# The state's base in a Runge-Kutta chain beside an expert FFN: a part of it made one stage ahead

## The chip, the cores and the metric

The kernel runs on one core of a Trainium2 chip. The metric is the device time of one execution in microseconds (us). Its engines appear in the profile as PE (TensorE's matmuls), PEld (its weight loads), DVE (VectorE), ACT (ScalarE), POOL (GpSimd) and SP (SyncE).

## The reference

`x` is 64 sequences of 64 steps of 512 numbers. First a chain of 64 Runge-Kutta steps runs over the steps, on a state `q` and a slow variable `p` of 64 x 512 each:

```
dq = q - q**3/3 - p + drive + tanh(q) @ coupling.T + bias
dp = 0.08 * (q + 0.7 - 0.8*p)
four stages a step, with increments dt/2, dt/2, dt, and the sum over 6; then clip to +-20
```

The `q` of every step (4096 rows of 512) goes through a shared SiLU FFN (704 hidden) and through the 2 of 8 experts (352 hidden each) that a sigmoid router picks and weights. The result is `x` plus both.

## The kernel before, in words

The state is held transposed, as 128 partitions x 256 elements in fp32 (`q[k]`, `p[k]`), `p` in a scaled form. Two steps make a tile of 128 rows, so there are 32 tiles, each with 8 stages (`i` = 0 to 7; `k = i % 4` is the stage of the Runge-Kutta step, counted from 0). A stage of the chain passes these lines:

- ACT: tanh of the state into PSUM (L608; L605 at the first stage of a step), its fp16 high part `th` (L610), the square over 3 into PSUM (L613, the tile `cube`, which the trace names `tanh`, as they share a bank).
- DVE: the low part of `th` (L810, `tanh_rest`), the cubic (L747), half of the base (L760, which adds `ref`, the state plus the drive, or at k = 3 the weighted sum in `q[1]`), then the whole base (L766, which adds the share of `p`). When TensorE is done the next state is `base` plus its product (L785; at k = 3 L781 and the clip L783).
- PE: 48 matmuls, 32 on the high part (L1047, L1048), then 16 on the low part (L1052).
- POOL: `vel = q - p` (L512); ACT scales it (L618); POOL adds it to `p` (L523). At k = 0 POOL also makes `ref` (L510), at k = 1 it changes `ref` and `drv` (L528, L529), at k = 3 it sums the `p` (L518, L520). The clamp of `p` is DVE's (L804).

Each engine works in the order in which its program is written out, with semaphore waits between engines. The FFN of earlier tiles is interleaved by hand. TensorE does, after the chain's matmuls of stage i: an up projection (L1071) at even stages, and a down projection (L1085) and the transposes of the next hidden tile (L1078) at odd ones. The transposes wait for DVE's `hidden` (L949), which multiplies ACT's SiLU (L633) with the other half. DVE issues `hidden` at stages 1 and 5 behind the new state and `sums`, and at stages 3 and 7 ahead of the new state. ACT issues the SiLU of stages 3 and 7 behind `velocity` (L618). The router's first matmuls (L1063) wait for the low part of the state's rows (L816). From tile 8 on the experts' jobs run too, two per tile, with L949 of stages 5 and 7; from then on POOL adds two results a tile by indirect DMA (L557) and in every second tile scatters rows (L539). Before that, up to stage 61, the engines split the experts' weights into fp16 pairs (L305, L309 on ACT, L319 on DVE, L316 on POOL). Routing is 44 small DVE instructions over two tiles, dealt out by tables between the parts of a stage.

The functions that matter: `base_of` and `next_state`, `sums`, `drive_of` and `tanh_rest` on DVE, `stage` on POOL, `tanh_of` on ACT, `drive_in` on SP (it waits on the semaphore `qsum`).

Of the kernel before, what the change touches and what calls it, by code (L numbers as in the profile page):

```python
# [14 lines left out]
P = 128  # L15
# [12 lines left out]

DT, EPS, ALPHA, BETA, CLAMP = 0.01, 0.08, 0.7, 0.8, 20.0
STEP = [DT / 2, DT / 2, DT, DT / 6]  # L30


SW = 2.0 ** 8
# [138 lines left out]
def build(nc, drive, cond, rows, coupling, bias, gate, gate_bias, up, down, out, xs):  # L172
    with ExitStack() as ctx:
        def sb(name, shape, dt=F32):
            return ctx.enter_context(nc.sbuf_tensor(name, shape, dt))

        def pb(name, shape, dt=F32):
# [2 lines left out]

        arena = sb("arena", [P, (E + 2) * W16 + AHEAD], F16)
        w = arena[:, 0:(E + 2) * W16].rearrange("p (e c) -> p e c", c=W16)
        late = [arena[:, (E + 2) * W16 + i * 2 * N:(E + 2) * W16 + (i + 1) * 2 * N] for i in range(3)]
        cw = sb("cw", [P, 2, NC, N], F16)
        gw = sb("gw", [P, 2, NC, E], F16)
        gb = sb("gb", [P, E])
# [3 lines left out]
        p = [sb(f"p{i}", [P, NC, B]) for i in range(3)]  # L190
        q, p = q + [q[2]], p + [p[2]]
        base = sb("base", [P, NC, B])
        vel = sb("vel", [P, NC, B])
        ref = sb("ref", [P, NC, B])
        th = sb("th", [P, 2, NC, B], F16)
# [5 lines left out]
        io = sb("io", [P, 2, GM, IOW])  # L201
        res = sb("res", [P, N])
        x_t = [late[i].rearrange("p (c t) -> p c t", t=P) for i in range(2)]
        y = [late[2].bitcast(F32), sb("y1", [P, N])]
        ident = sb("ident", [P, P])
        upper = sb("upper", [P, P], F16)
        ones = sb("ones", [P, P], F16)
# [36 lines left out]
                 "tanh_rdy th_rdy tl_rdy sq_rdy rk_mm cubic_rdy base_rdy next_raw q_rdy "  # L244
                 "v_rdy w_rdy p_rdy p0_rdy half_base ref_rdy ref2_rdy z_rdy third_rdy drv_in0 drv_in1 d_rdy "
                 "qsum psum1 psum3 psum3a psum4 qh_rdy qp_rdy "
                 "up_mm sg_rdy h_rdy ht_mm hth_rdy hts_rdy y_mm lg_mm sc_rdy route "
                 "chosen_rdy rank_mm idx_rdy list_rdy list_mm todo_rdy "
# [79 lines left out]
        def _(sp):  # L328
# [18 lines left out]
            def drive_in(pos, st):  # L347

                t = pos.tiles(STEPS, 0, st + STEPS)
                sp.wait_ge(s["qsum"], pos.tiles(3 * STEPS, 0, 3 * st + 2))  # L350
                sp.dma_start(drv[st][:], drive[t]).then_inc(s[f"drv_in{st}"], 16)

            def expert_rows_in(pos, x, row):
# [119 lines left out]
        def _(pool):  # L473
# [30 lines left out]
            def stage(pos, i):  # L504
                k, st = i % STAGES, i // STAGES
                g, t = pos.tiles(GS, 0, i), pos.tiles(STEPS, 0, st)
                pool.wait_ge(s["q_rdy"], g + 1)
                if k == 0:
                    pool.wait_ge(s["d_rdy"], t + 1)
                    tt(ref[:], q[0][:], drv[st][:], ALU.add).then_inc(s["ref_rdy"], 1)  # L510
                p_ready(pool, pos, i)
                tt(vel[:], q[k][:], p[k][:], ALU.subtract).then_inc(s["v_rdy"], 1)  # L512
                if k == 2:

                    pool.wait_ge(s["psum1"], t + 1)
                    pool.wait_ge(s["base_rdy"], g + 1)
                if k == 3:
                    tt(p[1][:], p[1][:], p[3][:], ALU.add).then_inc(s["psum3a"], 1)  # L518
                    pool.wait_ge(s["psum3a"], t + 1)
                    tt(p[1][:], p[1][:], p[0][:], ALU.subtract).then_inc(s["psum3"], 1)  # L520
                else:
                    pool.wait_ge(s["w_rdy"], g + 1)
                    tt(p[k + 1][:], p[0][:], vel[:], ALU.add).then_inc(s["p_rdy"], 1)  # L523
                if k == 1:

                    pool.wait_ge(s["half_base"], g + 1)
                    pool.wait_ge(s["ref_rdy"], t + 1)
                    tt(ref[:], ref[:], drv[st][:], ALU.add).then_inc(s["ref2_rdy"], 1)  # L528
                    tt(drv[st][:], drv[st][:], q[0][:], ALU.subtract).then_inc(s["z_rdy"], 1)  # L529
# [67 lines left out]
        def _(act):  # L597
            def tanh_of(pos, i):

                g = pos.tiles(GS, 0, i)  # L600
                src = q[i % STAGES]
                if i % STAGES == 0 and g:

                    act.wait_ge(s["next_raw"], g // STAGES)
                    act.activation(tanh, base[:], ACT.Tanh).then_inc(s["tanh_rdy"], 1)  # L605
                else:
                    act.wait_ge(s["q_rdy"], g + 1)
                    act.activation(tanh, src[:], ACT.Tanh).then_inc(s["tanh_rdy"], 1)  # L608
                act.wait_ge(s["tanh_rdy"], g + 1)
                act.activation(th[:, 0], tanh, ACT.Copy, scale=ST).then_inc(s["th_rdy"], 1)  # L610
                if i % STAGES == 0:
                    act.wait_ge(s["q_rdy"], g + 1)
                act.activation(cube, src[:], ACT.Square, scale=3.0 ** -0.5).then_inc(s["sq_rdy"], 1)  # L613

            def velocity(pos, i):
                g, k = pos.tiles(GS, 0, i), i % STAGES
# [96 lines left out]
        def _(dve):  # L713
# [15 lines left out]
            def next_tile(pos):  # L729
                return Pos(pos.tile + 1)  # L730
# [7 lines left out]
            def base_of(pos, i, ffn):  # L738

                k, st = i % STAGES, i // STAGES  # L740
                g, t = pos.tiles(GS, 0, i), pos.tiles(STEPS, 0, st)
                if k == 3:
                    dve.wait_ge(s["qsum"], 3 * t + 2)
                    stt(q[1][:], q[3][:], 1.0 / 3.0, q[1][:], ALU.mult, ALU.add).then_inc(s["qsum"], 1)

                dve.wait_ge(s["sq_rdy"], g + 1)
                stt(cube, cube, 1.0, q[k][:], ALU.subtract, ALU.mult).then_inc(s["cubic_rdy"], 1)  # L747
                if i == 0 and ffn:
                    end_of_tile(pos)
                if route_of(pos.tile):  # L750
                    g_route, table = route_of(pos.tile)
                    routing(g_route, table[i][0])
                if k < 2:
                    dve.wait_ge(s["ref_rdy"], t + 1)
                elif k == 2:
                    dve.wait_ge(s["ref2_rdy"], t + 1)
                else:
                    dve.wait_ge(s["qsum"], 3 * t + 3)
                dve.wait_ge(s["cubic_rdy"], g + 1)
                stt(cube, cube, -STEP[k], (q[1] if k == 3 else ref)[:], ALU.mult,  # L760
                    ALU.add).then_inc(s["half_base"], 1)
                if route_of(pos.tile):
                    routing(g_route, table[i][1])
                p_ready(dve, pos, i)
                dve.wait_ge(s["half_base"], g + 1)
                stt(base[:], p[k][:], -STEP[k] / BETA, cube, ALU.mult, ALU.add).then_inc(s["base_rdy"], 1)  # L766
                if k == 2:

                    stt(q[1][:], q[2][:], 2.0, q[1][:], ALU.mult, ALU.add).then_inc(s["qsum"], 1)

            def next_state(pos, i):
                k, st = i % STAGES, i // STAGES
                g, t = pos.tiles(GS, 0, i), pos.tiles(STEPS, 0, st)
                if k == 2:

                    dve.wait_ge(s["v_rdy"], g + 1)
                    dve.wait_ge(s["qsum"], 3 * t + 1)
                dve.wait_ge(s["base_rdy"], g + 1)
                dve.wait_ge(s["rk_mm"], g + 1)
                if k == 3:  # L780
                    stt(base[:], ps_rk[:], STEP[k] / (SW * ST), base[:], ALU.mult, ALU.add).then_inc(s["next_raw"], 1)  # L781
                    dve.wait_ge(s["next_raw"], t + 1)
                    dve.tensor_scalar(q[0][:], base[:], -CLAMP, CLAMP, ALU.max, ALU.min).then_inc(s["q_rdy"], 1)  # L783
                else:
                    stt(q[k + 1][:], ps_rk[:], STEP[k] / (SW * ST), base[:], ALU.mult, ALU.add).then_inc(s["q_rdy"], 1)  # L785

            def sums(pos, i):
# [11 lines left out]
                if k == 3:  # L799
                    dve.wait_ge(s["psum3"], t + 1)  # L800
                    dve.wait_ge(s["w_rdy"], g + 1)
                    stt(p[1][:], p[1][:], 1.0 / 3.0, vel[:], ALU.mult, ALU.add).then_inc(s["psum4"], 1)
                    dve.wait_ge(s["psum4"], t + 1)
                    dve.tensor_scalar(p[0][:], p[1][:], -CLAMP * BETA - ALPHA, CLAMP * BETA - ALPHA, ALU.max,  # L804
                                      ALU.min).then_inc(s["p0_rdy"], 1)

            def tanh_rest(pos, i):

# [151 lines left out]
            def tile_part(pos, chain, ffn, experts, before, more):  # L960
                g, table = route_of(pos.tile) or (0, ROUTE_LAST)
                routed = route_of(pos.tile) is not None
                for i in range(GS):
# [19 lines left out]
                        routing(g, table[i][3])  # L983
                    if chain:
                        sums(pos, i)
                        if i == 0:
                            drive_of(pos, 1)
                        if i == STAGES and more:
                            drive_of(next_tile(pos), 0)
# [26 lines left out]

            dve.wait_ge(s["set_up"], 1)
            drive_of(Pos(0), 0)
            for n in range(TILES + 1):
                if n == 1:  # L1020
                    dve.wait_ge(s["stored"], 16)
                tile_part(Pos(n), n < TILES, n > 0, X_AT[n] > 0,
                          n > 0 and X_AT[n - 1] > 0, n < TILES - 1)
# [239 lines left out]
```

## Time and profile before

| | us |
|---|---|
| three runs: median (lowest, highest) | 1386.59 (1384.61, 1389.38) |
| the profiled execution | 1387.69 |
| its span | 1386.0 |
| PE busy | 1230.2 |
| DVE busy | 1068.4 |
| POOL busy | 838.6 |
| ACT busy | 641.0 |

PE was granted a mean clock of 0.967. Taken from the starts of L781 in the timeline (one at the end of each step), tile 7 ends at 322 us, tile 18 lasts from 688.5 to 724.6 us, tile 19 from 724.6 to 761.7 us, and the last stage of the chain ends at 1199 us. A duration in a row counts from an instruction's start to its end. Starts of DVE's instructions may lie closer than that (L794 at 716.05, L949 at 716.38); where one needs the result of the one in front, they lie further apart (L747 at 717.55, L760 at 718.08).

### The profile page before, as it was taken

How to read it: one execution, taken by the hardware profiler on the slowest of the kernel's cores; microseconds unless marked ns; L12 is line 12 of the kernel's file. 1: busy time of each engine (PE TensorE's matmuls, PEld its weight loads, DVE VectorE, ACT ScalarE, POOL GpSimd, SP SyncE). 2: the span in 40 equal slices, each digit the busy share in tenths (PEclk: the TensorE clock that was granted, in tenths of full speed). 3: DMA queues.
4: the chain of work that ended last, by engine and by line, in shares of the span. 5: the costliest groups of instructions: out<-in, count | busy, mean ns of one | idle time of the engine just before them, and what ended most of it. 6: DMA issues, size and time to landing. Idle time of an engine off the chain costs nothing.

```text
span 1386.0 us, 45976 instructions
## 1 busy us (share of the span) xinstructions
PE 1230.2 (89%) x17700; PEld 879.6 (63%) x17700; DVE 1068.4 (77%) x3018; ACT 641.0 (46%) x1662; POOL 838.6 (61%) x1004
## 2 busy tenths in 40 slices
PE   3676667768999999999999999999999999989996
PEld 3555555555677676767676767677777777645553
DVE  7898898898888897889787888888888888631111
ACT  4655555554444544444444544444544454312221
POOL 5666767676666656665666675766666665542222
PEclk9898888899999999999999999999999999999999
DMA  7332324122433334343434343434344334355554
GB/s 250 128 93 93 116 88 131 36 55 55 79 79 63 79 58 94 52 90 58 86 61 94 63 92 54 94 63 89 68 78 78 72 75 64 85 154 83 86 83 62
DMA packets 172357, 117.19 MB, mean 85 GB/s; under 512 B 136112, under 2 KB 144432, under 8 KB 170864
## 3 DMA queue, kind: packets, MB, share of 16 engines
q1 hardware_dynamic: 156016, 76.16, 24.7%
q0 software_dynamic: 16128, 38.09, 13.7%
q8 instruction: 146, 2.39, 0.7%
q14 instruction: 67, 0.55, 0.1%
HBM read 39.95 MB, written 47.00 MB: 63 GB/s over the span
## 4 chain that ended last, share of the span: by engine, by line
PE 58%; DVE 22%; issue 6%; POOL 6%; ACT 6%; DMA 1%; SPq 0%; POOLq 0%; DVEq 0%
PE ps_g L1071 14%; PE ps_u L1071 14%; PE ps_y L1085 10%; PE ps_rk L1047 6%; PE ps_rk L1052 6%; PE ps_rk L1048 6%; POOL expert_rows L539 2%; DVE tanh L760 2%; DVE th L810 2%; DVE arena L319 2%; PE ps_t L1078 2%; DVE q L785 2%; DVE tanh L747 2%; DVE base L766 2%; ACT th L610 1%
## 5 line engine op out<-in xcount | busy, mean ns | idle before, releaser
L1047 PE MATMUL ps_rk<-th,cw 128*128 128x64 f16 x4096 | 282.3, 195 | 99.2 <-ACT th L610 87.8
L1047 PEld LDWEIGHTS ps_rk<-th,cw 128*128 128x128 f16 x4096 | 262.6, 99 | 118.3 <-ACT th L610 96.2
L1085 PE MATMUL ps_y<-arena,ht 128*128 (+3 forms) x1224 | 293.3, 385 | 1.8 <-DVE ht L953 1.6
L1048 PE MATMUL ps_rk<-th,cw 128*128 128x64 f16 x4096 | 282.0, 195 | 0.0
L1071 PE MATMUL ps_g<-arena 128*128 x864 | 261.2, 315 | 12.5 <-issue 6.3
L512 POOL TENSOR_TENSOR vel<-q,p 128x256 f32<-128x256 f32 x256 | 229.2, 895 | 60.5 <-DVE q L785 44.6
L523 POOL TENSOR_TENSOR p<-p,vel 128x256 f32<-128x256 f32 x192 | 143.7, 748 | 196.3 <-DVE base L766 119.0
L1048 PEld LDWEIGHTS ps_rk<-th,cw 128*128 128x128 f16 x4096 | 257.2, 99 | 6.4
L1071 PE MATMUL ps_u<-arena 128*128 x864 | 261.0, 315 | 0.0
L1071 PE MATMUL ps_g<-arena,qp 128*128 128x352 f16 x768 | 233.8, 317 | 0.0
L1071 PE MATMUL ps_u<-arena,qp 128*128 128x352 f16 x768 | 233.4, 317 | 0.0
L608 ACT ACTIVATE tanh<-q 128x256 f32<-128x256 f32 x193 | 74.8, 387 | 269.5 <-DVE q L785 266.7
L1085 PEld LDWEIGHTS ps_y<-arena,ht 128*128 128x128 f16 (+1 forms) x1224 | 114.0, 99 | 122.4 <-issue 11.0
L1052 PE MATMUL ps_rk<-th,cw 128*128 128x64 f16 x4096 | 168.9, 196 | 9.9 <-DVE th L810 9.7
L618 ACT ACTIVATE vel<-vel 128x256 f32<-128x256 f32 x256 | 106.0, 414 | 153.3 <-POOL vel L512 153.2
L949 DVE SCALAR_TENSOR_TENSOR hid<-ps_u,hid 128x352 f32<-128x352 f32 x136 | 70.4, 518 | 112.6 <-ACT hid L633 112.6
L1052 PEld LDWEIGHTS ps_rk<-th,cw 128*128 128x128 f16 x4096 | 143.0, 100 | 12.6 <-DVE th L810 11.8
L810 DVE SCALAR_TENSOR_TENSOR th<-tanh,th 128x256 f16<-128x256 f32 x256 | 107.1, 418 | 46.3 <-ACT tanh L613 45.1
L633 ACT ACTIVATE hid<-ps_g 128x352 f32<-128x352 f32 x136 | 62.4, 459 | 139.5 <-PE ps_u L1071 139.4
L510 POOL TENSOR_TENSOR ref<-q,drv 128x256 f32<-128x256 f32 x64 | 57.2, 894 | 112.9 <-DVE q L783 106.4
L1071 PEld LDWEIGHTS ps_g<-arena 128*128 128x128 f16 x864 | 85.1, 98 | 56.3 <-issue 15.2
L766 DVE SCALAR_TENSOR_TENSOR base<-p,tanh 128x256 f32<-128x256 f32 x256 | 107.9, 421 | 15.8 <-DVE tanh L760 0.9
(138 smaller groups left out, 2281.0 us busy)
## 6 DMA issues: line engine op xcount, KB each, us to landing
arena<-in_up SPq DMA_DIRECT2D x10, 1408.0 KB, 7.5
result<-res SPq DMA_DIRECT2D x33, 256.0 KB, 2.0
drv<-in_drive SPq DMA_DIRECT2D x64, 128.0 KB, 2.2
res<-in_rows SPq DMA_DIRECT2D x32, 256.0 KB, 3.7
arena<-in_down SPq DMA_DIRECT2D x20, 256.0 KB, 5.1
arena<-in_down SPq DMA_DIRECT2D x10, 192.0 KB, 6.1
arena<-expert_rows SPq DMA_TRANSPOSE x72, 4.1
tok<-expert_rows SPq DMA_DIRECT2D x72, 0.5 KB, 1.8
```

What stands on the lines that cost most here:

```text
L512: tt(vel[:], q[k][:], p[k][:], ALU.subtract).then_inc(s["v_rdy"], 1)
L523: tt(p[k + 1][:], p[0][:], vel[:], ALU.add).then_inc(s["p_rdy"], 1)
L608: act.activation(tanh, src[:], ACT.Tanh).then_inc(s["tanh_rdy"], 1)
L618: act.activation(vel[:], vel[:], ACT.Copy, scale=STEP[k] * EPS * BETA).then_inc(s["w_rdy"], 1)
L766: stt(base[:], p[k][:], -STEP[k] / BETA, cube, ALU.mult, ALU.add).then_inc(s["base_rdy"], 1)
L810: stt(th[:, 1], tanh, ST, th[:, 0], ALU.mult, ALU.subtract).then_inc(s["tl_rdy"], 1)
L949: stt(hid[:], ps_u[:, 0:H], SH / (SW * SX), hid[:], ALU.mult, ALU.mult).then_inc(s["h_rdy"], 1)
L1047: mm(ps_rk[:, o], lo, th[:, 0, k], start=o == k == 0, stop=False)
L1048: mm(ps_rk[:, o], hi, th[:, 0, k], start=False, stop=False)
L1052: last = mm(ps_rk[:, o], cw[:, 0, k, o * P:(o + 1) * P], th[:, 1, k], start=False, stop=o == k == NC - 1)
L1071: last = mm(ps[:, 0:H], x[:, a, k], weights(P, b, (2 * k + half) * H, H), start=k == 0 and a == b, stop=k == NC - 1 and a == 1)
L1085: last = mm(ps_y[:], ht[0:hn, a, k], weights(hn, b, UP + k * N, N), start=first and k == 0 and a == b, stop=final and k == len(HK) - 1 and ...
```

## The change

Per stage, DVE no longer makes the base in two steps behind the cubic. A new function `given_of` makes `given = rest - (step/BETA) * p` for the coming stage, at the end of the stage in front (behind `sums`); `rest` is the scaled drive at k = 0, `ref` at k = 1 and 2, and `q[1]` at k = 3. The share of the state itself goes into the cubic's factor: the square is scaled by step/3 and the cubic is `(cube - (step + own)) * q`, with `own` 1, 0, 0 and 1/3. The base is then `given - cube`. The instruction that added a third of `q[3]` to the sum (L744) goes. POOL waits for `given` where it waited for `base` (k = 2) and for the half base (k = 1). One of the two result buffers `y` moves into the arena to make room for `given`.

```diff
+OWN = [1.0, 0.0, 0.0, 1.0 / 3.0]
...
-        y = [late[2].bitcast(F32), sb("y1", [P, N])]
+        y = [late[2 + i].bitcast(F32) for i in range(2)]
...
-                sp.wait_ge(s["qsum"], pos.tiles(3 * STEPS, 0, 3 * st + 2))
+                sp.wait_ge(s["qsum"], pos.tiles(2 * STEPS, 0, 2 * st + 2))
...
                 if k == 2:

                     pool.wait_ge(s["psum1"], t + 1)
-                    pool.wait_ge(s["base_rdy"], g + 1)
+                    pool.wait_ge(s["given_rdy"], g + 1)
...
                 if k == 1:

-                    pool.wait_ge(s["half_base"], g + 1)
+                    pool.wait_ge(s["given_rdy"], g + 1)
...
-                act.activation(cube, src[:], ACT.Square, scale=3.0 ** -0.5).then_inc(s["sq_rdy"], 1)
+                act.activation(cube, src[:], ACT.Square,
+                               scale=(STEP[i % STAGES] / 3.0) ** 0.5).then_inc(s["sq_rdy"], 1)
...
-                if k == 3:
-                    dve.wait_ge(s["qsum"], 3 * t + 2)
-                    stt(q[1][:], q[3][:], 1.0 / 3.0, q[1][:], ALU.mult, ALU.add).then_inc(s["qsum"], 1)
-
                 dve.wait_ge(s["sq_rdy"], g + 1)
-                stt(cube, cube, 1.0, q[k][:], ALU.subtract, ALU.mult).then_inc(s["cubic_rdy"], 1)
+                stt(cube, cube, STEP[k] + OWN[k], q[k][:], ALU.subtract, ALU.mult).then_inc(s["cubic_rdy"], 1)
...
-                dve.wait_ge(s["cubic_rdy"], g + 1)
-                stt(cube, cube, -STEP[k], (q[1] if k == 3 else ref)[:], ALU.mult,
-                    ALU.add).then_inc(s["half_base"], 1)
                 if route_of(pos.tile):
                     routing(g_route, table[i][1])
-                p_ready(dve, pos, i)
-                dve.wait_ge(s["half_base"], g + 1)
-                stt(base[:], p[k][:], -STEP[k] / BETA, cube, ALU.mult, ALU.add).then_inc(s["base_rdy"], 1)
+                dve.wait_ge(s["cubic_rdy"], g + 1)
+                dve.wait_ge(s["given_rdy"], g + 1)
+                tt(base[:], given[:], cube, ALU.subtract).then_inc(s["base_rdy"], 1)
...
+            def given_of(pos, i):
+
+                k, st = i % STAGES, i // STAGES
+                t = pos.tiles(STEPS, 0, st)
+                p_ready(dve, pos, i)
+                if k == 0:
+                    dve.wait_ge(s["d_rdy"], t + 1)
+                    rest = drv[st]
+                elif k == 3:
+                    dve.wait_ge(s["qsum"], 2 * t + 2)
+                    rest = q[1]
+                else:
+                    dve.wait_ge(s["ref_rdy" if k == 1 else "ref2_rdy"], t + 1)
+                    rest = ref
+                stt(given[:], p[k][:], -STEP[k] / BETA, rest[:], ALU.mult, ALU.add).then_inc(s["given_rdy"], 1)
...
                         sums(pos, i)
+                        if i < GS - 1:
+                            given_of(pos, i + 1)
+                        elif more:
+                            given_of(next_tile(pos), 0)
                         if i == 0:
                             drive_of(pos, 1)
```

## Rows read from the trace of the kernel before

**Rows 1.** Windows: us, busy and count of PE, PEld, DVE, ACT, POOL, clock, DMA, GB/s

```profile
240.00:358.00 118.00, 90.15 (x1512) 68.77 (x1513) 103.92 (x283) 62.33 (x160) 79.19 (x91) 0.91 0.20 52
358.00:1200.00 842.00, 821.88 (x12521) 595.13 (x12520) 715.89 (x2118) 400.55 (x1092) 546.92 (x646) 1.00 0.38 75
```

**Rows 2.** Waits of PE, 358 to 1200 us: total us, times, longest

```profile
PE ps_rk L1047 <- ACT th L610: 12.4, 22, 0.8
PE ps_t L1078 <- DVE hid L949: 7.7, 13, 1.0
```

**Rows 3.** Timeline (start, us, engine, line), tile 18 stage 4, PE; brackets: idle before

```profile
708.57 0.20 PE L1047 MATMUL ps_rk<-th,cw 128*128 128x64 f16 x1 [0.31 <-ACT th L610]
```

**Rows 4.** Timeline, tile 19, end of stage 3 and begin of stage 4

```profile
744.30 0.55 PE L1078 MATMUL ps_t<-ident,hid 128*128 128x128 f32 x3 [0.57 <-DVE hid L949]
...
745.57 0.70 DVE L804 TENSOR_SCALAR p<-p 128x256 f32<-128x256 f32 x1
745.62 0.20 PE L1047 MATMUL ps_rk<-th,cw 128*128 128x64 f16 x1 [0.78 <-ACT th L610]
...
746.20 0.41 DVE L810 SCALAR_TENSOR_TENSOR th<-tanh,th 128x256 f16<-128x256 f32 x1
746.35 0.73 POOL L512 TENSOR_TENSOR vel<-q,p 128x256 f32<-128x256 f32 x1 [0.23 <-DVE p L804]
...
746.66 0.20 PE L1052 MATMUL ps_rk<-th,cw 128*128 128x64 f16 x1
```

**Rows 5.** Timeline, tile 18 stage 5

```profile
716.05 0.42 DVE L794 SCALAR_TENSOR_TENSOR p<-p 128x256 f32<-128x256 f32 x1
...
716.14 0.91 POOL L512 TENSOR_TENSOR vel<-q,p 128x256 f32<-128x256 f32 x1
716.38 0.52 DVE L949 SCALAR_TENSOR_TENSOR hid<-ps_u,hid 128x352 f32<-128x352 f32 x1
...
716.96 0.44 PE L1078 MATMUL ps_t<-ident,hid 128*128 128x128 f32 x2
```

**Rows 6.** Source lines of DVE: count, duration ns min/median/max, first and last start

```profile
L760 DVE SCALAR_TENSOR_TENSOR tanh<-tanh,ref x192: 409/433/433, 12.5 to 1192.4; 128x256 f32<-128x256 f32 x192
L794 DVE SCALAR_TENSOR_TENSOR p<-p x64: 411/601/1374, 17.9 to 1190.3; 128x256 f32<-128x256 f32 x64
L744 DVE SCALAR_TENSOR_TENSOR q<-q x64: 410/418/1510, 23.7 to 1196.1; 128x256 f32<-128x256 f32 x64
```

**Rows 7.** Timeline, tile 0 stage 5, DVE and POOL

```profile
34.99 0.56 DVE L794 SCALAR_TENSOR_TENSOR p<-p 128x256 f32<-128x256 f32 x1
...
35.23 0.91 POOL L512 TENSOR_TENSOR vel<-q,p 128x256 f32<-128x256 f32 x1
35.48 1.41 DVE L319 SCALAR_TENSOR_TENSOR arena<-arena 128x704 f16<-128x704 f32 x1
```

**Rows 8.** Timeline, tile 19 stage 5

```profile
752.81 0.93 DVE L794 SCALAR_TENSOR_TENSOR p<-p 128x256 f32<-128x256 f32 x1
...
753.42 0.90 POOL L529 TENSOR_TENSOR drv<-drv,q 128x256 f32<-128x256 f32 x1
...
753.67 0.51 DVE L949 SCALAR_TENSOR_TENSOR hid<-ps_u,hid 128x352 f32<-128x352 f32 x1
...
754.24 0.55 PE L1078 MATMUL ps_t<-ident,hid 128*128 128x128 f32 x3
```

**Rows 9.** Timeline, tile 18 stage 1, DVE and PE

```profile
698.20 0.52 DVE L949 SCALAR_TENSOR_TENSOR hid<-ps_u,hid 128x352 f32<-128x352 f32 x1
...
699.12 0.49 PE L1078 MATMUL ps_t<-ident,hid 128*128 128x128 f32 x3
```

**Rows 10.** Timeline, tile 19 stage 2, ACT and POOL

```profile
735.70 0.41 ACT L618 ACTIVATE vel<-vel 128x256 f32<-128x256 f32 x1
...
736.84 0.79 POOL L523 TENSOR_TENSOR p<-p,vel 128x256 f32<-128x256 f32 x1 [2.11 <-DVE base L766]
```

**Rows 11.** Timeline, tile 19 stage 0, DVE

```profile
727.03 0.50 DVE L816 SCALAR_TENSOR_TENSOR qp<-q,qp 128x256 f16<-128x256 f32 x1
```

More of the change, by code:

```diff
@@ L182, in build @@
         w = arena[:, 0:(E + 2) * W16].rearrange("p (e c) -> p e c", c=W16)
-        late = [arena[:, (E + 2) * W16 + i * 2 * N:(E + 2) * W16 + (i + 1) * 2 * N] for i in range(3)]
+        late = [arena[:, (E + 2) * W16 + i * 2 * N:(E + 2) * W16 + (i + 1) * 2 * N] for i in range(4)]
         cw = sb("cw", [P, 2, NC, N], F16)
@@ L192, in build @@
         base = sb("base", [P, NC, B])
+        given = sb("given", [P, NC, B])
         vel = sb("vel", [P, NC, B])
@@ L243, in build @@
                  "w_in0 w_in1 w_in2 w_in3 w_in4 w_hi w_lo w_scaled w_lo_pool "
-                 "tanh_rdy th_rdy tl_rdy sq_rdy rk_mm cubic_rdy base_rdy next_raw q_rdy "
-                 "v_rdy w_rdy p_rdy p0_rdy half_base ref_rdy ref2_rdy z_rdy third_rdy drv_in0 drv_in1 d_rdy "
+                 "tanh_rdy th_rdy tl_rdy sq_rdy rk_mm given_rdy cubic_rdy base_rdy next_raw q_rdy "
+                 "v_rdy w_rdy p_rdy p0_rdy ref_rdy ref2_rdy z_rdy third_rdy drv_in0 drv_in1 d_rdy "
                  "qsum psum1 psum3 psum3a psum4 qh_rdy qp_rdy "
@@ L752, in base_of @@
                     routing(g_route, table[i][0])
[L753 to L758, printed above, removed]
-                dve.wait_ge(s["cubic_rdy"], g + 1)
-                stt(cube, cube, -STEP[k], (q[1] if k == 3 else ref)[:], ALU.mult,
-                    ALU.add).then_inc(s["half_base"], 1)
                 if route_of(pos.tile):
                     routing(g_route, table[i][1])
-                p_ready(dve, pos, i)
-                dve.wait_ge(s["half_base"], g + 1)
-                stt(base[:], p[k][:], -STEP[k] / BETA, cube, ALU.mult, ALU.add).then_inc(s["base_rdy"], 1)
+                dve.wait_ge(s["cubic_rdy"], g + 1)
+                dve.wait_ge(s["given_rdy"], g + 1)
+                tt(base[:], given[:], cube, ALU.subtract).then_inc(s["base_rdy"], 1)
                 if k == 2:
@@ L776, in next_state @@
                     dve.wait_ge(s["v_rdy"], g + 1)
-                    dve.wait_ge(s["qsum"], 3 * t + 1)
+                    dve.wait_ge(s["qsum"], 2 * t + 1)
                 dve.wait_ge(s["base_rdy"], g + 1)
@@ L1018, in _ @@
             drive_of(Pos(0), 0)
+            given_of(Pos(0), 0)
             for n in range(TILES + 1):
```

## The prediction

> **What bounds the kernel now.** I read the windows first, then TensorE's waits, the timeline of a pair of tiles, and the spread of single lines. From 358 to 1200 us TensorE works 821.9 of 842 us and DVE 715.9; from 240 to 358 us it is TensorE 90.2 and DVE 103.9 of 118 [rows 1]. So there are two regimes. In the first eight tiles (to 322 us, where the experts' weights are still being split) DVE sets the pace. In the 24 tiles after them TensorE does: all its real waits from 358 to 1200 us are 12.4 us for `th` and 7.7 us for the hidden tile, in 35 places [rows 2]. What DVE saves there can return at most these 20 us. What DVE delivers late to TensorE is paid in full, unless it falls on one of these holes.
>
> The tiles go in pairs, one with the first half of routing ("even"), one with the second ("odd"), 35.8 and 37.1 us long. I read one pair, 688 to 762 us, which stands for the other eleven. Its holes: 0.31 us in the even tile at stage 4 [rows 3], and 0.57 + 0.78 us in the odd tile at stages 3 and 4 [rows 4].
>
> **What the change does to DVE.** Per stage one instruction of about 0.42 us between the square and the new state goes (L760, 409 to 433 ns); the last stage of a step loses L744 too (64 times). L766 becomes a subtraction with the same operands' homes (one in PSUM, one in SBUF); it keeps L760's time. A new instruction, `given`, is issued behind `sums` of the stage before, ahead of `drive_of`, `hidden`, the weight pieces and `tanh_rest`. DVE starts about 0.33 us apart when it needs nothing of the instruction in front (716.05 to 716.38 [rows 5]), about 0.53 when it does (L747 at 717.55, L760 at 718.08). The direct gain is thus 0.2 to 0.53 us a stage behind `tanh_rest` and 0.34 us more a step, against 0.33 us ahead of `tanh_rest`.
>
> The point is where the operands of `given` lie: `p` and `ref` (or `drv`, `q1`), both in SBUF. L760 reads one operand from PSUM and never exceeds 433 ns. L794 and L744 read two from SBUF; their medians are 601 and 418 ns, and they reach 1374 and 1510 ns [rows 6]. Those excesses lie beside a POOL `tensor_tensor`. In tile 0 POOL's `vel` runs from 35.23 to 36.14 us; the DVE piece issued at 35.48 takes 1.41 us (its shortest is 0.88) though it is second in a row: L794 at 34.99 ran, POOL got in behind it, and the piece had to wait until 36.14 [rows 7]. So two such DVE instructions in a row do not hold POOL off. That is just what `given` is behind L794: the next two-SBUF instruction after it, while POOL's `vel` of the new stage is waiting. I price it at wait plus 0.33 us.
>
> The Trainium skill ("SBUF — State Buffer", Who interferes with whom) has this as an exclusive lock: a DVE instruction with two SBUF inputs against a GpSimd one that reads SBUF, whoever issues first goes and the other blocks fully. The rows of DVE and POOL above agree. By it `given` would go ahead of `vel` wherever it issues first, which decides between the forecast and the fourth case below.
>
> **Stage 5, every tile with experts (24 times).** In the even tile DVE does L794 at 716.05, `hidden` (L949) from 716.38 to 716.90, and TensorE's transpose L1078 takes it at 716.96 without a hole before it [rows 5]. POOL's `vel` is busy until 716.14 + 0.91 = 717.05. Now `given` stands ahead of L949: it ends some 0.3 us behind `vel`, at 717.35, L949 starts at 717.27 instead of 716.38 and ends at 717.79, 0.89 late. About 0.1 us of that was spare, so TensorE stands 0.80 us. In the odd tile L949 starts at 753.67 and the transpose at 754.24, already at its heels; L529 holds POOL until 753.42 + 0.90 = 754.32 [rows 8], so `given` ends at 754.62 and L949 starts at 754.55: 0.88 us late, all of it paid. No hole lies between this and the next tile's stage 3, and POOL's and ACT's part of that hole hangs on `q` of stage 2, which comes from TensorE and slides too. Bounds: 0 if `given` slips in ahead of POOL, 1.2 us if POOL is later still. I take 0.80 + 0.88 = 1.68 us a pair.
>
> **Stage 1.** The same three instructions. L949 at 698.20 + 0.52 = 698.72 has 0.4 us before the transpose at 699.12 [rows 9]; 0.9 us late makes a stall of 0.5. But in the even tile the hole of 0.31 (with the issue around it about 0.47) at stage 4 was made by DVE's own chain through L865, L744 and L760, which gets shorter, so it closes: net 0. In the odd tile the stall falls into the larger hole behind POOL. Bounds -0.3 to +0.5; I take 0.
>
> **POOL at stage 2.** `p` (L523) no longer waits for `base`: it started at 736.84, while its other input, ACT's `vel`, was ready at 735.70 + 0.41 = 736.11 [rows 10]. It moves forward by about 0.65 us, and with it the scatter DMAs behind it, `vel` of stage 3, and the hole at stages 3 and 4 of the odd tile. But the late half of `th` (L810, 746.20 to 746.61) is already what the last third of the chain's matmuls starts on (746.66), and `given` for stage 4 comes ahead of it, 0.33 to 0.43 us [rows 4]. Gain left: 0.2 us a pair. Bounds 0 to 0.65.
>
> **Stage 7 into the next tile.** `given` sits between the clamp of `p` (L804) and L810. It delays POOL's next `vel`, and by that the state's rest L816, which runs 0.50 us at 727.03 because `vel` overlaps it [rows 11] and which the router's first matmul waits for. I take 0.3 us in the odd half of the pair, 0 in the even one, the lower end; bounds 0 to 1.0. At stages 0, 2, 4, 6 `given` takes 0.3 to 0.7 us out of DVE's slack before the tanh is done, and TensorE has an up projection or the like still to do: 0.
>
> Per pair: 1.68 + 0 - 0.2 + 0.3 = 1.8 us; for 12 pairs +21.6 us.
>
> **The first eight tiles.** Here each stage is DVE's own length. Saved per tile: eight times about 0.2 us (L760 with its dependency gap, less `given`) and twice 0.34 us for L744, 2.3 us, 18 us in eight tiles. Lost: `given` adds a turn in the alternation with POOL at four to six stages a tile, at 0.4 to 0.7 us each; the weight pieces behind it then wait for POOL's next instruction, as L319 did [rows 7]. That is 1.6 to 4.2 us a tile, 13 to 34 us. L744's own waits go (up to 1.1 us each) and POOL's L523 is freed. Bounds: -12 and +14 us. I take 0, since the two estimates overlap. The last 186 us contain no stage and stay.
>
> **Sum.** The profiled execution took 1387.69 us (span 1386.0), 1.1 us above the median of 1386.59. 1387.7 + 21.6 + 0 = 1409; I put 1408, taking 1.3 us off to stand on the median's level.
>
> **Rivals.**
> 1. *The cover holds* (faster). POOL never stands between L794 and `given`, or the transposes have more room than the modelled matmul ends show. Then stage 5 costs nothing: steady part 12 x (0.3 - 0.2 - 0.47) = -4 us, first tiles up to -18 us: 1366 us. For it: DVE's path behind `tanh_rest` really is shorter, and DVE is on the chain. Against it stand [rows 7].
> 2. *DVE's count alone decides* (a little faster). 64 instructions fewer, of which 16 lie in DVE's own regime: 16 x 0.34 = 5.4 us, everywhere else nothing: 1382 us. For it: TensorE hides the rest. Beside it: the Trainium skill ("VectorE: DVE Perf Modes", Rules for kernel authors) advises to cut the number of instructions, as each drains the pipe anyway; by that alone the time would be this one. Against counting only stand the long instances of single lines [rows 6].
> 3. *Loss and gain cancel.* The stage 5 stalls come, and the first tiles give all 18 us back: 1387.7 + 21.6 - 18 = 1391 us.
> 4. *POOL also wins at stages 3 and 7.* `vel` waits for the same semaphore from L804 as `given`: L804 is over at 746.27 and POOL started at 746.35 [rows 4]; DVE's own next start would be near 746.30. If POOL is first, L810 is 0.7 us later still, twice a tile, with room for some: about +1.8 us a pair, 1409 + 22 = 1431 us.
>
> **How the numbers follow.** The forecast has 0.56, rival 1 0.17, rival 2 0.07, rival 3 0.11, rival 4 0.09. A measurement of this kernel tells apart some 0.3% (4 us). Slower: 0.56 + 0.09 + half of rival 3 = 0.70. Same: the rest of rival 3 and a share of rival 2, 0.08. Faster: 0.22. The forecast's own range is 1396 to 1423 (1.2 to 2.2 us a pair, and half the bounds of the first tiles). The range of 8 in 10 leaves out rival 1's better half and most of rival 4: 1374 to 1425.
>
> **What would show it.** In the new trace the `given` line has a spread like L794's: median above 500 ns at stages 1 and 5, near 420 at stage 3. `hidden` (L949) of stage 5 starts 0.8 to 0.9 us later behind its `q`, and TensorE's waits for L949 from 358 to 1200 us grow from 7.7 to some 25 to 30 us, with tiles of about 36.7 and 38 us. POOL's wait for `base` (119 us) is gone. If the waits for L949 stay under 10 us, stage 5 was wrong and rival 1 holds. If the tiles before 322 us change by more than 14 us in either way, the first regime was mis-sized. If `given` of stages 4 and 0 shows 1.1 us, it is rival 4.

## The result and the profile after

The changed kernel is slower: 1420.62 us median (1418.26 to 1421.41, 4 runs) against 1386.84 (1384.61 to 1389.38, 4 runs), a ratio of 1.0240, interval 1.0218 to 1.0262. Its profiled execution took 1419.84 us, 32.2 more than that of before. The forecast was 1408 in a range of 1374 to 1425, so sign and range held, and about 12 us are to be accounted for.

Windows of the changed kernel, with the columns of [rows 1]:

```profile
240.00:358.00 118.00, 88.23 (x1375) 67.49 (x1374) 103.19 (x251) 60.19 (x152) 78.43 (x87) 0.83 0.21 48
358.00:1200.00 842.00, 811.18 (x12303) 583.99 (x12300) 712.37 (x2037) 400.67 (x1073) 553.98 (x632) 1.00 0.39 72
```

TensorE works 10.7 us less in the same 842 us: a tile holds the same work for it, but fewer tiles fit in. Its waits there, against [rows 2]:

```profile
PE ps_t L1089 <- DVE hid L955: 23.7, 45, 0.9
PE ps_rk L1063 <- DVE th L816: 4.4, 11, 0.4
PE ps_rk L1058 <- ACT th L612: 2.4, 11, 0.3
```

The wait for the hidden tile (L955, which was L949) tripled, from 7.7 us in 13 places to 23.7 in 45 (25 to 30 forecast). POOL's wait for `base`, 119 us before, is gone, as forecast. The wait for `th`'s high part nearly vanished: 12.4 to 2.4 us. The low part of `th` (L816, was L810) is new in the list.

The source lines (count behind the first names; the last group of a row gives one of several forms) of `given`, of `base` and of L784 (which was L794), as in [rows 6]:

```profile
L811 DVE SCALAR_TENSOR_TENSOR given<-p,ref x128: 409/939/1615, 14.1 to 1220.9; 128x256 f32<-128x256 f32 x128
L811 DVE SCALAR_TENSOR_TENSOR given<-p,drv x64: 424/426/427, 11.1 to 1212.9; 128x256 f32<-128x256 f32 x64
L811 DVE SCALAR_TENSOR_TENSOR given<-p,q x64: 424/762/2046, 20.6 to 1225.2; 128x256 f32<-128x256 f32 x64
...
L756 DVE TENSOR_TENSOR base<-given,tanh x256: 360/414/422, 11.9 to 1227.2; 128x256 f32<-128x256 f32 x128
...
L784 DVE SCALAR_TENSOR_TENSOR p<-p x64: 408/417/1008, 16.9 to 1219.8; 128x256 f32<-128x256 f32 x64
```

`given` needs 0.42 us when it is left alone. Made at stages 3 and 7 (from `drv`) it always is, which excludes rival 4: the longest of 64 took 0.427 us. At stages 1 and 5 it takes about 0.95, at stage 6 0.76, and single ones at stages 2 and 6 take up to 2.05. The subtraction, with `cube` in PSUM, never exceeds 0.42.

This is tile 18 stage 5 in the timeline, the place of [rows 5]:

```profile
734.65 0.42 DVE L775 SCALAR_TENSOR_TENSOR q<-ps_rk,base 128x256 f32<-128x256 f32 x1
...
735.07 0.41 DVE L784 SCALAR_TENSOR_TENSOR p<-p 128x256 f32<-128x256 f32 x1
...
735.15 0.91 POOL L514 TENSOR_TENSOR vel<-q,p 128x256 f32<-128x256 f32 x1 [0.90 <-DVE q L775]
735.40 0.95 DVE L811 SCALAR_TENSOR_TENSOR given<-p,ref 128x256 f32<-128x256 f32 x1
...
736.27 0.51 DVE L955 SCALAR_TENSOR_TENSOR hid<-ps_u,hid 128x352 f32<-128x352 f32 x1
...
736.84 0.55 PE L1089 MATMUL ps_t<-ident,hid 128*128 128x128 f32 x3 [0.51 <-DVE hid L955]
```

POOL's `vel` gets in behind L784 and ends at 736.06. `given`, issued at 735.40, ends 0.29 us behind that. `hidden` starts 0.87 us behind `given`, and the trace has TensorE idle for 0.51 us before the transpose. That counts from a modelled matmul end; counted from start to start the loss is larger. From the first matmul of the down projection to the transpose it was 1.95 us (715.01 to 716.96, [rows 5]) and is 2.62 (734.22 to 736.84), 0.67 more. The down projection before:

```profile
715.01 2.11 PE L1085 MATMUL ps_y<-arena,ht 128*128 128x512 f16 x9
```

and with the change:

```profile
734.22 2.11 PE L1096 MATMUL ps_y<-arena,ht 128*128 128x512 f16 x9
```

In the odd tile, the place of [rows 8], it is L531 of POOL that stands between, and the stall is 0.85 (0.84 from start to start):

```profile
772.73 0.91 POOL L531 TENSOR_TENSOR drv<-drv,q 128x256 f32<-128x256 f32 x1
...
772.98 0.94 DVE L811 SCALAR_TENSOR_TENSOR given<-p,ref 128x256 f32<-128x256 f32 x1
...
773.84 0.51 DVE L955 SCALAR_TENSOR_TENSOR hid<-ps_u,hid 128x352 f32<-128x352 f32 x1
...
774.41 0.44 PE L1089 MATMUL ps_t<-ident,hid 128*128 128x128 f32 x2 [0.85 <-DVE hid L955]
```

I laid the starts of the 256 new states (the DVE lines that read `ps_rk` and `base`) of both traces beside each other. The table has the change of time against before in us; the rows of the experiments are used below. Each row is one profiled execution. That of POOL free of `base` took 3.9 us more than its median, the others lie within 2 us of theirs.

| kernel | tiles 0 to 7 | tile 8 | tiles 9 to 31 | by the 256th state |
|---|---|---|---|---|
| the change | +10.6 | +2.5 | +17.3 | +30.4 |
| `given` with one SBUF operand | -2.3 | +1.2 | -7.4 | -8.5 |
| `given` behind `hidden` at stages 1, 5 | +10.3 | -0.9 | +3.1 | +12.5 |
| `given` behind `hidden`, everywhere just ahead of `tanh_rest` | +4.0 | -1.3 | -1.1 | +1.6 |
| `given` behind `tanh_rest` | +3.6 | -1.0 | -5.1 | -2.5 |
| `given` in its own stage | -2.9 | -1.4 | -15.7 | -20.0 |
| before, and POOL free of `base` | +1.3 | -0.4 | -16.0 | -15.1 |

### The profile page after: what moved, and what is told of

It is laid out like the page before. It is cut to its first block, busy times and chain, and to the rows that moved or that the text cites. A ratio compares the mean times of both kernels' runs of the same rounds, so it can differ in the third digit from the quotient of the medians.

```text
span 1418.1 us, 45912 instructions
## 1 busy us (share of the span) xinstructions
PE 1250.5 (88%) x17700; PEld 893.3 (63%) x17700; DVE 1091.3 (77%) x2954; ACT 649.1 (46%) x1662; POOL 863.1 (61%) x1004
## 4 chain that ended last, share of the span: by engine, by line
PE 52%; DVE 27%; issue 9%; POOL 6%; ACT 3%; DMA 1%; SPq 0%; POOLq 0%; DVEq 0%
PE ps_g L1082 13%; PE ps_u L1082 13%; PE ps_rk L1063 6%; PE ps_y L1096 6%; DVE given L811 6%; PE ps_rk L1058 5%; PE ps_rk L1059 5%; PE ps_t L1089 3%; POOL expert_rows L541 2%; DVE p L794 2%; DVE th L816 2%; DVE p L784 2%; DVE q L775 2%; DVE hid L955 2%; DVE tanh L746 1%
## 5 line engine op out<-in xcount | busy, mean ns | idle before, releaser
L1058 PE MATMUL ps_rk<-th,cw 128*128 128x64 f16 x4096 | 289.1, 197 | 70.8 <-ACT th L612 60.0
L1058 PEld LDWEIGHTS ps_rk<-th,cw 128*128 128x128 f16 x4096 | 270.1, 100 | 86.6 <-ACT th L612 67.1
L514 POOL TENSOR_TENSOR vel<-q,p 128x256 f32<-128x256 f32 x256 | 245.0, 957 | 110.6 <-DVE q L775 92.6
L1059 PE MATMUL ps_rk<-th,cw 128*128 128x64 f16 x4096 | 289.0, 197 | 0.0
L1059 PEld LDWEIGHTS ps_rk<-th,cw 128*128 128x128 f16 x4096 | 264.0, 101 | 6.7
L525 POOL TENSOR_TENSOR p<-p,vel 128x256 f32<-128x256 f32 x192 | 148.9, 775 | 147.7 <-ACT vel L621 147.7
L1063 PE MATMUL ps_rk<-th,cw 128*128 128x64 f16 x4096 | 173.4, 199 | 27.3 <-DVE th L816 26.9
L559 POOL DMA_INDIRECT result<-arena,tok x72 | 117.3, 1629 | 128.6 <-ACT arena L657 97.8
L955 DVE SCALAR_TENSOR_TENSOR hid<-ps_u,hid 128x352 f32<-128x352 f32 x136 | 70.4, 518 | 127.1 <-ACT hid L636 127.1
L1063 PEld LDWEIGHTS ps_rk<-th,cw 128*128 128x128 f16 x4096 | 147.3, 102 | 32.8 <-DVE th L816 32.5
L775 DVE SCALAR_TENSOR_TENSOR q<-ps_rk,base 128x256 f32<-128x256 f32 x192 | 80.5, 419 | 86.0 <-PE ps_rk L1063 82.6
L1082 PEld LDWEIGHTS ps_g<-arena 128*128 128x128 f16 x864 | 85.4, 99 | 57.2 <-issue 15.7
```

What stands on the lines that cost most here:

```text
L559: pool.indirect_dma_start(out=out[:, :], out_offset=bass.IndirectOffsetOnAxis(ap=tok[pos.xjobs(x) % TAGS][:, 0:1], axis=0), in_=y[pos.xjob ...
L955: stt(hid[:], ps_u[:, 0:H], SH / (SW * SX), hid[:], ALU.mult, ALU.mult).then_inc(s["h_rdy"], 1)
L1058: mm(ps_rk[:, o], lo, th[:, 0, k], start=o == k == 0, stop=False)
L1059: mm(ps_rk[:, o], hi, th[:, 0, k], start=False, stop=False)
L1063: last = mm(ps_rk[:, o], cw[:, 0, k, o * P:(o + 1) * P], th[:, 1, k], start=False, stop=o == k == NC - 1)
L1082: last = mm(ps[:, 0:H], x[:, a, k], weights(P, b, (2 * k + half) * H, H), start=k == 0 and a == b, stop=k == NC - 1 and a == 1)
```

## The experiments

The theory: `given` reads two operands from SBUF, so it takes turns with POOL's additions; where it lands behind POOL it holds up `hidden`, the weight pieces and `tanh_rest`. Rival A: it is only the place and the length of one more DVE instruction there. Rival B: POOL's changed waits, or the fold itself, cost.

**One operand instead of two.** This separates the theory from rival A. The instruction keeps its place, waits and length; it leaves out the rest and the factor.

```diff
-                stt(given[:], p[k][:], -STEP[k] / BETA, rest[:], ALU.mult, ALU.add).then_inc(s["given_rdy"], 1)
+                dve.tensor_reduce(given[:], p[k][:].rearrange("p c (b o) -> p c b o", o=1), AXIS.X, ALU.add).then_inc(s["given_rdy"], 1)
```

> The changed kernel with `given` at the same place, behind the same waits and of the same length, but as a reduce that reads one operand from SBUF instead of two (it leaves out the rest and the factor, so the output is another). Theory (turns with POOL): `given` is 0.42 to 0.45 us everywhere, `hidden` of stages 1 and 5 starts 0.33 us late instead of 0.85, most of the extra time goes: 1385 to 1402 us. Rival A (it is the place and length of one more DVE instruction ahead of `hidden` and `tanh_rest`, whatever it reads): 1414 to 1424 us. Rival B (POOL's changed waits): also 1414 to 1424.

Measured: 1378.12 us (1377.51 to 1379.39), ratio to before 0.9929 (0.9912 to 0.9946). It is 42.5 us faster than the change and lies 7 us below the theory's range; both rivals (1414 to 1424) are out as the whole cause. The source line of `given`:

```profile
L811 DVE TENSOR_REDUCE given<-p x256: 404/419/422, 11.5 to 1186.4; 128x256 f32<-128x256 f32 x128
```

None of 256 was held up. In the window from 358 to 1200 us TensorE no longer waits for L955 at all (23.7 us in the change). Both regimes lose their cost: tiles 0 to 7 go from +10.6 to -2.3, tiles 9 to 31 from +17.3 to -7.4. The data differ here, but no instruction's shape depends on them.

**The fold without the move.** `given` is made between the cubic and the subtraction of its own stage.

```diff
                 stt(cube, cube, STEP[k] + OWN[k], q[k][:], ALU.subtract, ALU.mult).then_inc(s["cubic_rdy"], 1)
...
+                given_of(pos, i)
...
                 tt(base[:], given[:], cube, ALU.subtract).then_inc(s["base_rdy"], 1)
```

> The changed kernel with `given` made in its own stage, between the cubic and the subtraction: the fold without the move. Theory (turns with POOL at the old place): nothing stands ahead of `hidden` and `tanh_rest`; the chain behind `tanh_rest` has as many instructions as before, L744 is gone, one dependency gap is filled, POOL gets its p (stage 2) some 0.5 us earlier: 1370 to 1388 us. Rival A (place and length) says the same. Rival B (POOL's changed waits or the fold itself cost): over 1400 us.

Measured: 1366.95 us (1364.53 to 1368.8), ratio 0.9845 (0.9826 to 0.9863): faster than both kernels. Rival B is out: the fold gains, and the move out of the stage costs 54 us. In its own stage `given` meets POOL too: it takes 0.86 us at stage 7, and the longest took 1.25, but `tanh_rest` and the `hidden` of stages 1 and 5 no longer stand right behind it. TensorE's waits from 358 to 1200 us:

```profile
PE ps_rk L1054 <- ACT th L612: 9.0, 12, 0.8
PE ps_l L1070 <- DVE todo L952: 0.4, 1, 0.4
```

**`given` behind `hidden`, just ahead of `tanh_rest`.**

```diff
                     if chain:
+                        if i < GS - 1:
+                            given_of(pos, i + 1)
+                        elif more:
+                            given_of(next_tile(pos), 0)
                         tanh_rest(pos, i)
```

> The changed kernel with `given` moved behind `drive_of`, `hidden`, the weight pieces and `hidden_rest`, just ahead of `tanh_rest`. Theory: the stalls of stages 1 and 5 behind `hidden` go (0.8 us each in 24 tiles at stage 5, about 20 us), the first eight tiles keep their loss in part: 1396 to 1408 us, with TensorE's waits for L955's line under 15 us from 358 to 1200 us. Rival A: the same sign, but no more than 0.33 us a stage: 1408 to 1416. Rival B: 1418 to 1422.

Measured: 1389.28 us (10 runs), ratio 1.0013 (1.0004 to 1.0023), 31 us less than the change. The direction is the theory's, but the time lies 7 us below its range (1396 to 1408), as the first tiles gave more back than expected (from +10.6 to +4.0) and the steady part all of its loss. The wait for L955's line is gone from the window from 358 to 1200 us; that for the low part of `th` is there instead:

```profile
PE ps_rk L1058 <- ACT th L612: 9.3, 12, 0.8
PE ps_rk L1063 <- DVE th L816: 7.6, 23, 0.4
```

**Only the two swaps of stages 1 and 5.** This measures the prediction's largest term by itself.

```diff
-                        if i < GS - 1:
+                        if i % STAGES != 1 and i < GS - 1:
                             given_of(pos, i + 1)
-                        elif more:
+                        elif i == GS - 1 and more:
...
                         hidden(pos, i // 2)
+                    if chain and i % STAGES == 1:
+                        given_of(pos, i + 1)
```

> The changed kernel with one pair of instructions swapped: at stages 1 and 5 `given` comes right behind `hidden` instead of right ahead of it; the other six stages as they are. It measures the prediction's largest term alone (0.80 + 0.88 us a pair of tiles at stage 5, nothing at stage 1). Theory: 20 us less than the changed kernel's 1420.6: 1397 to 1405 us. Rival (the turns cost at every stage alike, stages 1 and 5 are a quarter of them): 1408 to 1416 us.

Measured: 1398.66 us (1397.12 to 1399.77), 22.0 us less than the change and in the theory's range. Tiles 0 to 7 keep their loss (+10.3), tiles 8 to 31 go from +19.8 to +2.2, which is 17.6 us; 2.1 of the rest fall behind the last stage. So in the steady part the stall at the transpose is nearly the whole net loss.

**The cost of the instruction alone.** The kernel before gets one more instruction at that place, with two SBUF operands and then with one. Nobody reads its result. As in the change, one `y` buffer moves into the arena to make room.

```diff
                         sums(pos, i)
+                        if i < GS - 1 or more:
+                            after = pos if i < GS - 1 else next_tile(pos)
+                            p_ready(dve, after, (i + 1) % GS)
+                            stt(given[:], p[(i + 1) % STAGES][:], 0.5, base[:], ALU.mult, ALU.add)
```

> The kernel before with one more DVE instruction at the place where the change puts `given`: two operands in SBUF, its result read by nobody, the same wait for p. Nothing is saved. Theory: the whole cost of the move without its gain: steady tiles +0.9 to 1.3 us each, first tiles +2 to 4 us each: 1425 to 1450 us. Rival A: 0.33 us in the stages where DVE is tight, some 100 of them: 1400 to 1420. Rival B (POOL's waits are as before here): 1387 to 1395.

In the second kernel the last line is a reduce over an axis of one, which reads `p` alone.

> The kernel before plus one DVE instruction at the place of the changed kernel's `given`, as in the run that read two SBUF operands (1497 us), but a reduce that reads one; its result is read by nobody. Theory: the turns with POOL go, the length of 0.42 us ahead of `hidden` and `tanh_rest` stays. The pair of changed kernels with two and one operands differed by 42 us; here the instruction's mean was 0.73 us against 0.42, 255 times: 1425 to 1458 us. Rival (only the length counts): above 1480 us.

Measured: 1497.48 us with two operands, ratio 1.0791 (1.0766 to 1.0816), and 1422.16 with one, 1.0254 (1.0237 to 1.0271). The lines:

```profile
L990 DVE SCALAR_TENSOR_TENSOR given<-p,base x255: 409/426/2187, 14.9 to 1306.6; 128x256 f32<-128x256 f32 x128
```

```profile
L990 DVE TENSOR_REDUCE given<-p x255: 401/411/421, 14.2 to 1229.7; 128x256 f32<-128x256 f32 x128
```

I had the first far too low (1425 to 1450): two operands cost 110 us, and 75 of them are the second operand. The mean was 0.734 us against 0.412, 255 times 0.32 is 82 us: here nearly every wait came through to the end. The plain length costs 35 us (3 us below my range), so rival A is not nothing. In the change it is paid back: with one operand it is 9 us faster than the kernel before.

**POOL free of `base`.** The kernel before, with a buffer of its own for p of stage 3.

```diff
-        q, p = q + [q[2]], p + [p[2]]
+        q, p = q + [q[2]], p + [sb("p3", [P, NC, B])]
...
                     pool.wait_ge(s["psum1"], t + 1)
-                    pool.wait_ge(s["base_rdy"], g + 1)
```

> The kernel before with one thing of the change alone: POOL's add at stage 2 does not wait for `base` (here because p of stage 3 has a buffer of its own; one `y` buffer moves into the arena to make room). Theory of the prediction's step: 0.65 us a pair of tiles off the hole at stages 3 and 4, 12 pairs, a little in the first tiles: 1376 to 1383 us. Rival (POOL's earlier start is of no use): 1385 to 1390 us.

Measured: 1370.23 us (1369.21 to 1374.12), ratio 0.9878 (0.9862 to 0.9895), 17 us faster, outside my range (1376 to 1383) and twice the 0.65 us a pair that it rests on. POOL's line, whose wait for `base` was 119 us before:

```profile
L522 POOL TENSOR_TENSOR p<-p,vel x192: 722/728/1012, 13.3 to 1178.0; 128x256 f32<-128x256 f32 x192
its engine sat idle before it (us, times) until:
  ACT vel L617: 145.6, 192
```

All of it falls from tile 8 on (-16.4; +1.3 ahead), where POOL issues the scatter DMAs. A pair of tiles gains 1.4 us, nearly all at TensorE's stage 3: 0.5 in the even tile and 0.8 in the odd one (the table in the next section). The prediction had priced only the odd one.

**The change with POOL waiting for `base` again**, and **the fold in place with POOL waiting for `base`**:

```diff
                     pool.wait_ge(s["psum1"], t + 1)
-                    pool.wait_ge(s["given_rdy"], g + 1)
+                    pool.wait_ge(s["base_rdy"], g + 1)
```

> The changed kernel, but POOL's add at stage 2 waits for `base`, as before the change. Theory: the changed kernel holds POOL's gain too, so it is hidden in its 1420.6 us and the move costs more than the 33 us seen: 1430 to 1440 us. Rival (with DVE late as it is there, POOL's start is of no use): 1419 to 1424 us.

> `given` between the cubic and the subtraction (1367 us), but POOL's add at stage 2 waits for `base`, as in the kernel before: the fold without POOL's earlier start. Theory: POOL's earlier start alone was worth 17 us on the kernel before (1370 us), the fold some 3 us: 1381 to 1386 us. Rival (both gains come from the fold's shorter chain, through POOL): 1367 to 1375 us.

Measured: 1435.8 us (1434.84 to 1437.29) for the first, so POOL's earlier start is worth 15 us inside the change too. For the second 1371.67 us (1369.55 to 1372.92), outside my range and in the rival's. The fold alone gains 15 us, POOL's start alone 17, both 21. They don't add up, so they shorten the same path in part. That an earlier `base` lets POOL start earlier explains little of it: with the fold alone POOL still waits 112.4 us for `base`, against 119.0 before.

**`given` behind `tanh_rest`.**

```diff
                         tanh_rest(pos, i)
+                        if i < GS - 1:
+                            given_of(pos, i + 1)
+                        elif more:
+                            given_of(next_tile(pos), 0)
```

> The changed kernel with `given` issued right behind `tanh_rest`, still in the stage in front. Theory (turns with POOL, and what stands ahead of `hidden` and `tanh_rest`): POOL's `vel` is over by then, nothing of TensorE's hangs on it; against the kernel that makes `given` between the cubic and the subtraction (1367 us) the dependency gap behind the cubic stays open, 0.1 to 0.2 us a stage where DVE is tight: 1366 to 1378 us. Rival (any place in the stage in front costs): 1385 us or more.

Measured: 1385.16 us (1382.27 to 1386.09), ratio 0.9983 (0.9974 to 0.9993), outside the theory's range by 7 us and where the rival had it (1385 or more). I had overlooked stages 3 and 7, where POOL's `vel` starts late, behind the clamp of `p`, and is running just then:

```profile
L811 DVE SCALAR_TENSOR_TENSOR given<-p,ref x128: 407/418/983, 16.2 to 1189.4; 128x256 f32<-128x256 f32 x128
L811 DVE SCALAR_TENSOR_TENSOR given<-p,drv x64: 427/832/841, 11.9 to 1181.3; 128x256 f32<-128x256 f32 x64
```

The same instruction that always got through at once ahead of `tanh_rest` (0.426 us in the change) now takes 0.83. That it makes the 18 us to the place between cubic and subtraction is not shown: in place `given` is held up at other stages.

**In place, and POOL free of `given`.**

```diff
-        given = sb("given", [P, NC, B])
+        given = base
...
-        q, p = q + [q[2]], p + [p[2]]
+        q, p = q + [q[2]], p + [sb("p3", [P, NC, B])]
...
-                    pool.wait_ge(s["given_rdy"], g + 1)
```

> `given` between the cubic and the subtraction (1367 us), and p of stage 3 in a buffer of its own, so that POOL's add at stage 2 waits for nothing of DVE's but the sum of p. Theory: in the 1367 us kernel POOL waited 39 us in all for `given` there; in the odd tiles it moves the scatter DMAs and `vel` forward: 1358 to 1365 us. Rival (no use): 1365 to 1369 us.

Measured: 1366.09 us (1362.92 to 1368.57), ratio 0.9857 (0.984 to 0.9874): not told apart from the kernel with `given` in place. The rival held; POOL's remaining 39 us of waiting cost nothing.

## Why the prediction was right, and where not

**`given` behind POOL's addition: right.** It gave 0.9 us more ahead of `hidden` at stage 5; the new `q` to `hidden` went from 0.75 to 1.62 us in the even tile (+0.87, forecast +0.89), from 1.28 to 2.12 in the odd one (+0.84, forecast +0.88). Two to one operand shows that it is the second SBUF operand. The Trainium skill's lock ("SBUF — State Buffer", Who interferes with whom) agrees with the trace in both orders: issued behind `vel`, `given` took 0.95 us; `given` of stages 3 and 7, issued just ahead of `vel`, took 0.43, and it was `vel` that took longer (0.96 at 765.22 below, 0.73 in [rows 4]). That kept rival 4 (1431 us) away.

**The stall of stage 5: right, a little too large.** From start to start it is 0.67 us in tile 18 against 0.80, and 0.84 in the odd tile against 0.88. In tile 18 the new state now comes 0.43 us behind the first matmul of the down projection (734.22 to 734.65), where it came 0.62 behind it before (715.01 to 715.63), and that takes 0.19 off. Over tiles 9 to 30 the stage grew by 0.76 us in the even tile and 0.84 in the odd one, 1.60 a pair for the forecast 1.68.

**Stage 1: the stall was right, its cover was not.** The stall is there, 0.36 us in tile 18 and 0.52 from start to start, and the holes of stages 3 and 4 have shrunk (12.4 to 2.4 us of waits for ACT's `th`):

```profile
718.80 0.33 PE L1089 MATMUL ps_t<-ident,hid 128*128 128x128 f32 x1 [0.36 <-DVE hid L955]
```

But what closed them was mostly POOL's earlier start, which the forecast had at 0.2 us a pair. The table has the length of a stage, from TensorE's last matmul of the chain in it to that in the next, in us, even / odd tile, mean of tiles 9 to 30:

| kernel | stage 1 | stage 3 | stage 5 |
|---|---|---|---|
| before | 3.67 / 3.73 | 4.16 / 5.55 | 3.68 / 3.89 |
| the change | 4.25 / 4.25 | 3.72 / 4.64 | 4.44 / 4.73 |
| the change, POOL waiting for `base` | 4.25 / 4.25 | 4.31 / 5.25 | 4.56 / 4.73 |
| before, POOL free of `base` | 3.67 / 3.67 | 3.68 / 4.72 | 3.68 / 3.88 |

The stalls of stage 1 cost 1.1 us a pair. Without POOL's start the holes would have taken back only 0.15 of it, so the net was some 0.95 and not 0. The even tile's hole, which the prediction expected DVE's shorter chain to close, stays open then (4.31 against 4.16), and in the kernel before POOL's start alone closes it (3.68).

**POOL at stage 2: far too small.** Forecast 0.2 us a pair; inside the change it is worth 1.3 (the second and third row, and 13.6 us over tiles 8 to 31). The limit by the low part of `th` is there, but it takes only a part of the gain. The trace has it in the odd tile, [rows 4] before:

```profile
765.18 0.43 DVE L811 SCALAR_TENSOR_TENSOR given<-p,drv 128x256 f32<-128x256 f32 x1
765.22 0.96 POOL L514 TENSOR_TENSOR vel<-q,p 128x256 f32<-128x256 f32 x1 [0.23 <-DVE p L794]
765.52 0.42 DVE L816 SCALAR_TENSOR_TENSOR th<-tanh,th 128x256 f16<-128x256 f32 x1
...
766.00 0.64 PE L1063 MATMUL ps_rk<-th,cw 128*128 128x64 f16 x16 [0.40 <-DVE th L816]
```

`given` stands 0.34 us ahead of L816, and the last third of the matmuls waits 0.40.

**Stage 7 into the next tile: too large, and in the other tile.** Forecast 0.3 us in the odd tile. The router's first matmul starts later in the even one: 0.17 us behind the chain's last matmul where it was 0.03 (0.42 in tile 18). In the odd tiles it has not moved.

**The steady part: right as a sum, and partly by luck.** Even tiles take 36.4 us and odd ones 38.0 (35.8 and 37.2 before): 1.5 us a pair in place of 1.8. With tile 8, which lost 2.5, the 24 tiles lost 19.8 us; the sum had 21.6. Stage 5, its largest term, was sized well. But the loss of stage 1 was taken about 1 us a pair too small, and the gain of POOL's start about 1 us a pair too small as well, and these two misses of some 12 us each cancel.

**The first eight tiles: the term that was mis-sized.** Taken as 0 in bounds of -12 and +14, it is +10.6 us. The prediction set a gain of 18 us against turns with POOL of 13 to 34 us and met them at the gain's full size. With one SBUF operand, so without turns, the same kernel gains 2.3 us there: that is what the gain of 18 came to. The turns cost the other 12.9 us, the low end of their estimate. In place the fold gives 2.9 us there, which says the same of the gain. Why it is so small was not shown. TensorE's granted clock may be part of it, which I had not counted: from 240 to 358 us it was 0.83 of full speed on average after and 0.91 before, in a stretch where TensorE was busy for 88 and 90 of 118 us. With one operand it was 0.90. How much of the 10.6 us is the clock's was not separated.

The stretch behind the last stage gave 1.7 us more, with no stage in it. That is within the spread of single runs. Of the rivals, the first (the cover holds) fell on L955's waits, the second (only the count of instructions) on the time itself, the third (the first tiles give 18 us back) on the first tiles, which lost. The Trainium skill ("VectorE: DVE Perf Modes", Rules for kernel authors) advises to cut the number of DVE instructions; the fold has 64 fewer and gains 15 us once it stays in its stage, which agrees. Whether the count or the shorter wait behind the cubic makes that gain was not separated.

## What to carry to other kernels

Before an instruction is moved into a stretch where its engine has slack, ask which memories its operands lie in and what POOL does at the new place: an operand in PSUM made the old instruction immune, and two in SBUF made its successor a 0.95 us one where 0.42 was planned. Look at what is queued behind it in program order, as the price is paid by that (here a transpose 0.1 us from its limit), not by the instruction: in place `given` is held up by POOL at some stages too, and that kernel is the faster one. A sum that comes out right can hold two terms that are wrong, which shows only when one is undone at a time. And a change that loses can hold a part that wins: undone step by step, this one left a kernel 1.5% faster than the one it started from.

## What the hardware showed beyond the expected

A DVE instruction with two SBUF operands can be held up by two POOL instructions in a row. The longest of the added ones in the kernel before, issued while POOL's indirect DMA ran, ended 0.39 us behind the `vel` that followed:

```profile
450.25 1.58 POOL L558 DMA_INDIRECT result<-arena,tok  x1 [0.15 <-POOL p L524]
...
450.79 2.19 DVE L990 SCALAR_TENSOR_TENSOR given<-p,base 128x256 f32<-128x256 f32 x1
451.30 1.29 POOL L513 TENSOR_TENSOR vel<-q,p 128x256 f32<-128x256 f32 x1
```

How much of such waits reaches the kernel's time depends on what stands behind them. In the kernel before with the added instruction, 82 us of added duration came out as 75 us with DVE busy 83% of the time. In the change, `given` took 167 us in all with two operands and 106 with one, and these 60 us came out as 42.5.
